# Layer 0 sums normalised rows per node and relation ahead of the relation matrices; every record scatter pass runs in the first part

## The edit

Layer 0 now sums before it multiplies. The table holds only the normalised rows (6272 of them, written in 7 batches). A gathered tile is multiplied by a one-hot matrix of 128 columns, one for each of 8 nodes and 16 relations that begin at the tile's first node. Each tile's sum is no longer gathered in PSUM over 11 tiles: it is added by itself, 128 x 256 values, into a ring in SBUF that holds three blocks of 2048 keys. When a block of nodes is complete, 32 matmuls multiply the keys of each relation with its matrix and sum them in PSUM, and ScalarE zeroes the block in the ring. The second dense product of a block is written to DRAM beside the base row, so that rows of 512 values are read back in the selection. The step overlaps the sums of step i with the matrices of block i-1 and the dense part of block i-2. All 49 scatter passes run in the first part; nothing is kept back. The keys are made once, between the first two passes. The expert weights are loaded once the last block is multiplied.

```diff
-    table0 = nc.dram_tensor("table0", (NPAD * RELS, D), F32, kind="Internal").ap()
+    table0 = nc.dram_tensor("table0", (NPAD, D), F32, kind="Internal").ap()
     table1 = nc.dram_tensor("table1", (NPAD, D), F32, kind="Internal").ap()
-    base_d = nc.dram_tensor("base_d", (NPAD, D), F32, kind="Internal").ap()
+    base_d = nc.dram_tensor("base_d", (NPAD, 2, D), F32, kind="Internal").ap()
...
+            sp.dma_start(norm_all.rearrange("p (g t) -> p g t", t=TG),
+                         norm0.rearrange("g p t -> p g t")).then_inc(s_rn, 16)
...
+            sp.wait_ge(d0["trans"], BLOCKS)
+            sp.dma_start(ew1_sb, ew1.rearrange("e (k p) n -> p e k n", p=P)).then_inc(s_ew, 16)
+            sp.dma_start(ew2_sb, ew2.rearrange("e (c p) n -> p e c n", p=P)).then_inc(s_ew, 16)
...
-                    sp.dma_start(bbuf[t % 2], rows(base_d, t)).then_inc(m_in[t % 2], 16)
+                    sp.dma_start(bbuf[t % 2], base_d[t * MB * P:(t + 1) * MB * P, :, :]
+                                 .rearrange("(m p) a d -> p m a d", p=P)).then_inc(m_in[t % 2], 16)
...
+            def step0(i, r, folds):
                 for s in range(SLOTS):
                     wait(pool, l0["idx"][s], i + 1)
-                    wait(pool, l0["mm"][s], i)
+                    wait(pool, l0["sum"], SLOTS * UNITS * (i - 1) + UNITS * (s + 1))
                     hold(pool)
                     gather(s)
...
-            pool.wait_ge(c_rec, 4 * BLOCKS)
-            for k in range(len(LATE_PAIRS)):
-                for t in range(PASS_TILES):
-                    pool.indirect_dma_start(records, bass.IndirectOffsetOnAxis(ap=late_place[k][:, t:t + 1], axis=0),
-                                            late_rec[k][:, t, :], None).then_inc(c_late, 16)
...
-            def table_and_places(b, q, times, scattered, late=None):
-                bucket_onehots(b, 0, c_ob)
-                for c in range(T_CHUNKS):
-                    if c + 1 < NSPLIT:
-                        bucket_onehots(b, c + 1, c_ob)
-                    if c % 2 == 0:
-                        evict(b, q, times, c)
-                    if c < NSPLIT:
-                        place_split(b, c)
-                finish_pass(b, q, scattered, late)
...
+            def place_pass(i, q, scattered):
+                bucket_onehots(i, 0, c_ob)
+                for k in range(NSPLIT):
+                    if k + 1 < NSPLIT:
+                        bucket_onehots(i, k + 1, c_ob)
+                    place_split(i, k)
+                finish_pass(i, q, scattered)
...
+            def norm_batch(t):
+                xq, nq = xbuf[t % 2], nbuf[t % 2]
...
+                    dve.wait_ge(n_out[t % 2], 16 * (t // 2))
+                for m in range(MB):
+                    dve.tensor_scalar(nq[:, m, :], xq[:, m, :], mv[:, m, 0:1], rstd[:, m:m + 1],
+                                      ALU.subtract, ALU.mult).then_inc(n_h, 1)
+                dve.wait_ge(n_h, MB * (t + 1))
...
+                dve.wait_ge(s_dst, 16)
+                dve.tensor_copy(key_all[0:1, :], dst_all[0:1, :]).then_inc(w_first, 1)
...
+                    key_step(dve.tensor_copy(first_i[:, at_:at_ + n_], bank[:, 0:n_]))
+                key_step(dve.tensor_tensor(key_all, dst_all, first_i, ALU.subtract))
+                key_step(dve.tensor_reduce(ext[:, 0:1], key_all, AX_X, ALU.max))
...
+            def make_idx(i, s):
                 wait(dve, l0["rows"][s], 16 * TG * i)
-                make_idx(s)
-                dve.tensor_scalar(drel[:, s, :], eint[:, s, 2, :], gmin[:, bass.ds(SLOTS * i + s, 1)], None,
-                                  ALU.subtract).then_inc(l0["rel"][s], 1)
-                wait(dve, l0["rel"][s], i + 1)
-                wait(dve, l0["mm"][s], i)
+                dve.tensor_copy(idx[:, s, :], src_all[:, bass.ds(PASS_TILES * i + TG * s, TG)]
+                                ).then_inc(l0["idx"][s], 1)
+            def make_onehots(i, s):
+                wait(dve, l0["sum"], SLOTS * UNITS * (i - 1) + UNITS * (s + 1))
+                dve.tensor_copy(kn[:, s, :, :], key_norm[:, :, bass.ds(PASS_TILES * i + TG * s, TG)]
+                                ).then_inc(l0["kn"][s], 1)
...
+            def slot_columns(i, s):
+                dve.load(at_regs, ring_at[0:1, bass.ds(PASS_TILES * i + TG * s, TG)])
+                return [dve.snap(r, min_val=0, max_val=RING_KEYS - RELS) for r in at_regs]
+            def add_units(i, s, columns, units):
+                for u in units:
+                    dve.wait_ge(l0["sum"], SLOTS * UNITS * i + UNITS * s + u + 1)
+                    bank = ps_seg[(UNITS * s + u) % SLOTS]
+                    for t in range(2 * u, min(2 * u + 2, TG)):
+                        wait(dve, l0["add"], PASS_TILES * i + TG * s + t)
+                        cols = acc[:, :, bass.ds(columns[t], KEYS)]
+                        dve.tensor_tensor(cols, cols, bank[:, (t % 2) * KD * KEYS:(t % 2 + 1) * KD * KEYS]
+                                          .rearrange("p (k w) -> p k w", k=KD), ALU.add).then_inc(l0["add"], 1)
...
+            def node_sum(b):
+                dve.wait_ge(d0["trans"], b + 1)
                 dve.wait_ge(d0["x_in"], 16 * (b + 1))
                 wait(dve, d0["base"], b)
-                dve.tensor_tensor(z[:, 0:D], ps_t[:, 0:D], xb[:, :], ALU.add).then_inc(d0["x1"], 1)
+                dve.tensor_tensor(z[:, 0:D], ps_x[:, 0:D], xb[:, :], ALU.add).then_inc(d0["x1"], 1)
                 dve.wait_ge(d0["x1"], b + 1)
...
+            def step0(i, r, folds):
+                more = not (isinstance(i, int) and i == STEPS - 1)
+                started = not isinstance(i, int) or i >= 1
+                routed = not isinstance(i, int) or i >= 2
+                columns = slot_columns(i, 0)
+                if routed:
+                    dve.wait_ge(l0["zero"], i - 1)
+                add_units(i, 0, columns, range(UNITS))
+                if started and r % RBLOCKS == 0:
+                    fold_ring_end(i, folds)
+                if more:
+                    make_idx(i + 1, 0)
+                    make_onehots(i + 1, 0)
+                if routed:
+                    node_route(i - 2)
+                columns = slot_columns(i, 1)
+                add_units(i, 1, columns, range(UNITS))
+                if more:
+                    make_idx(i + 1, 1)
+                    make_onehots(i + 1, 1)
+                if routed:
+                    node_ffn(i - 2)
+                if started:
+                    node_sum(i - 1)
+                columns = slot_columns(i, 2)
+                add_units(i, 2, columns, range(SLOTS))
+                if started:
+                    norm_apply(d0, i - 1, z[:, 0:D], h[:, :])
+                add_units(i, 2, columns, range(SLOTS, UNITS))
+                if started:
+                    node_base(i - 1)
+                if more:
+                    make_idx(i + 1, 2)
+                    make_onehots(i + 1, 2)
...
+            def out0(b):
                 act.wait_ge(d0["base"], b + 1)
-                act.dma_start(base_d[bass.ds(b * P, P), :], base[:, :]).then_inc(d0["out"], 16)
+                act.wait_ge(d0["yw"], b + 1)
+                act.dma_start(base_d[bass.ds(b * P, P), :, :].rearrange("p a d -> p (a d)"),
+                              base2[:, :, :].rearrange("p a d -> p (a d)")).then_inc(d0["out"], 16)
...
+            def zero_block(b, r):
+                act.wait_ge(d0["trans"], b + 1)
+                slot = r % RBLOCKS
+                act.activation(acc[:, :, slot * BLOCK_KEYS:(slot + 1) * BLOCK_KEYS],
+                               zero49[:, 0:1].unsqueeze(1).broadcast_to([P, KD, BLOCK_KEYS]),
+                               ACT.Copy).then_inc(l0["zero"], 1)
+            def step0(b, r):
+                ffn0(b - 1)
+                block_std(d0, b)
+                out0(b - 1)
+                zero_block(b, r)
...
+            def sum_units(i, s):
+                pe.wait_ge(l0["rows"][s], 16 * TG * (i + 1))
+                pe.wait_ge(l0["oh"][s], i + 1)
+                for u in range(UNITS):
+                    n = UNITS * s + u
+                    if n >= SLOTS:
+                        pe.wait_ge(l0["add"], PASS_TILES * i + added_by(n - SLOTS))
+                    else:
+                        wait(pe, l0["add"], PASS_TILES * i - PASS_TILES + added_by(SLOTS * UNITS + n - SLOTS))
+                    for t in range(2 * u, min(2 * u + 2, TG)):
+                        for k in range(KD):
+                            at_ = ((t % 2) * KD + k) * KEYS
+                            ins = pe.matmul(ps_seg[n % SLOTS][:, at_:at_ + KEYS], ring[:, s, t, k * P:(k + 1) * P],
+                                            onehot[s][t], start=True, stop=True)
+                    ins.then_inc(l0["sum"], 1)
+            def transform(b, r, part):
+                slot = r % RBLOCKS
+                half = RELS // 2
+                for rel in range(half * part, half * (part + 1)):
```

(199 more changed lines are left out.)

546 lines of the change are left out of this document (194 added, 352 removed).

## The program it belongs to

```python
# x: (6250, 256) f32; src, dst, edge_type_16 (0..15): (206250,); weight: (16, 256, 256)
h = layernorm(x)
transformed = einsum('ni,rio->rno', h, weight)
msg = transformed[rel_type, src] * norm
x = x + segment_sum(msg, dst, num_segments=6250)
# layer 0, dense: w = layernorm(x) @ wr + br; the rows with the 3124 largest w get
#   x + h + w * (gelu(h @ w1 + b1) @ w2 + b2), with h = layernorm(x); the others get x + h
# layer 1, graph: side = segment_sum(edge_weight * layernorm(x)[dst], src), two 256x256 products
# layer 1, dense: 8 experts of width 512, the two best by a gate; x = x + sum
```

## Baseline

| | us |
|---|---|
| time of the kernel, median of 3 runs | 6686.46 |
| span of the profiled execution | 6695.6 |
| TensorE busy in the span | 5080.8 (76%) |
| GpSimd busy | 4808.5 (72%) |
| VectorE busy | 3394.5 (51%) |
| ScalarE busy | 1046.1 (16%) |
| window 2262 to 4110 (1848 us, gathers of layer 0): TensorE / VectorE busy | 1364.8 / 565.1 |
| the same window: granted TensorE clock, share of full speed | 0.70 |
| window 4345 to 6515 (2170 us, layer 1): TensorE busy; granted clock | 2154.7; 0.98 |

### Profiler output for the unedited kernel

One profiled execution on the slowest core, in us unless ns is written; L12 is line 12 of the kernel. 1 busy time (PEld: TensorE's weight loads), 2 busy tenths in 40 slices (PEclk: granted clock), 3 DMA queues, 4 the chain that ended last, 5 costly groups with the idle time before them and its releaser, 6 DMA issues.

```text
span 6695.6 us, 105708 instructions
## 1 busy us (share of the span) xinstructions
PE 5080.8 (76%) x31670; PEld 4266.4 (64%) x31670; DVE 3394.5 (51%) x10988; ACT 1046.1 (16%) x2751; POOL 4808.5 (72%) x4981
## 2 busy tenths in 40 slices
PE   5565565665626777777777774399999999999999
PEld 3222232222316777677777773389999999999998
DVE  8566565665642333333333334556666666666663
ACT  0000000000000111111111111012222222222223
POOL 2777777777777777777777777777777777777760
PEclk9788787888865777777777776589999999999999
DMA  2111111111123333333333332433333333333361
GB/s 111 59 55 67 55 55 55 68 55 67 55 91 103 112 112 112 113 112 112 113 112 112 112 112 55 143 113 114 114 114 109 108 109 108 109 108 109 108 96 16
DMA packets 397405, 629.55 MB, mean 94 GB/s; under 512 B 218474, under 2 KB 280946, under 8 KB 390676
## 3 DMA queue, kind: packets, MB, share of 16 engines
q0 software_dynamic: 212304, 441.24, 24.0%
q10 hardware_dynamic: 21168, 115.61, 4.3%
q1 hardware_dynamic: 163860, 71.89, 4.1%
HBM read 494.70 MB, written 133.65 MB: 94 GB/s over the span
## 4 chain that ended last, share of the span: by engine, by line
POOL 48%; PE 34%; issue 16%; DVE 1%; DMA 1%; POOLq 0%; DVEq 0%; ACT 0%; ACTq 0%; SPq 0%
POOL ring L610 22%; POOL records L588 21%; PE ps_seg L1616 11%; PE ps_y L1603 10%; PE ps_h L1594 10%; POOL records L644 2%; POOL ring L655 1%; PE ps_seg L1571 1%; PE ps_t L1635 0%; DVE onehot L710 0%; PE ps_t L1420 0%; DMA out_x<-w_sb 0%; PE ps_t L1580 0%; PE ps_seg L1511 0%; DMA records<-rec_out,place_i 0%
## 5 line engine op out<-in xcount | busy, mean ns | idle before, releaser
L610 POOL DMA_INDIRECT ring<-table,idx x1617 | 1538.7, 952 | 493.0 <-issue 490.5
L655 POOL DMA_INDIRECT ring<-table,rec_in x1536 | 1470.6, 957 | 539.2 <-issue 467.6
L588 POOL DMA_INDIRECT records<-rec_out,place_i x1452 | 1449.0, 998 | 546.3 <-issue 440.3
L1511 PE MATMUL ps_seg<-onehot,ring 128*128 128x64 f32 x6468 | 965.2, 325 | 267.2 <-DMA ring<-table,idx 267.2
L1511 PEld LDWEIGHTS ps_seg<-onehot,ring 128*128 128x128 f32 x6468 | 957.5, 240 | 277.9 <-DMA ring<-table,idx 275.4
L1616 PE MATMUL ps_seg<-onehot,ring 128*128 128x64 f32 x6144 | 772.2, 281 | 140.6 <-DMA ring<-table,rec_in 139.2
L1616 PEld LDWEIGHTS ps_seg<-onehot,ring 128*128 128x128 f32 x6144 | 757.5, 200 | 148.5 <-DMA ring<-table,rec_in 145.0
L1257 DVE TENSOR_TENSOR acc<-acc,ps_seg 128x128 f32 x1728 | 497.9, 288 | 637.7 <-PE ps_seg L1616 351.3
L1594 PEld LDWEIGHTS ps_h<-hT,arena 128*128 128x128 f32 x6272 | 760.1, 192 | 19.4 <-issue 1.7
L1594 PE MATMUL ps_h<-hT,arena 128*128 128x128 f32 x6272 | 768.1, 276 | 0.7 <-issue 0.7
L1603 PE MATMUL ps_y<-arena,hid 128*128 128x256 f32 x3136 | 765.3, 387 | 4.3 <-DVE w_sb L1230 4.3
(11 more groups left out here) (229 smaller groups left out, 5644.7 us busy)
## 6 DMA issues: line engine op xcount, KB each, us to landing
table<-arena ACTq DMA_DIRECT2D x49, 2048.0 KB, 6.6
ring<-table,idx POOLq DMA_INDIRECT x1617, 2.7
ring<-table,rec_in POOLq DMA_INDIRECT x1536
records<-rec_out,place_i POOLq DMA_INDIRECT x1452
arena<-in_ew SPq DMA_DIRECT2D x2, 4096.0 KB, 20.5
rec_in<-records SPq DMA_DIRECT2D x441, 6.0 KB, 1.8
xa<-in_x SPq DMA_DIRECT2D x49, 128.0 KB
xb<-in_x SPq DMA_DIRECT2D x49, 128.0 KB, 2.1
```

Of the source, the lines that this page charges most:

```text
L588: pool.indirect_dma_start(records, bass.IndirectOffsetOnAxis(ap=place_i[:, q, t:t + 1], axis=0), rec_out[:, q, t, :], None).then_inc(c_out ...
L610: pool.indirect_dma_start(ring[:, s, t, :], None, table0, bass.IndirectOffsetOnAxis(ap=idx[:, s, t:t + 1], axis=0)).then_inc(l0["rows"][s] ...
L655: pool.indirect_dma_start(bring[s][:, t, :], None, table1, bass.IndirectOffsetOnAxis(ap=rec_in[:, s, t, 0:1], axis=0)).then_inc(b_rows[s], 16)
L1511: ins = pe.matmul(ps_seg[s][:, k * WIN:(k + 1) * WIN], ring[:, s, t, k * P:(k + 1) * P], onehot[:, s, t, :], start=(t == 0), stop=(t == TG ...
```

## Measured

New time over old: 1.0835, so slower.

The changed kernel takes 7244.86 us, the median of 4 runs (7242.38 to 7250.24), against 6687.68 us for the kernel before (4 runs here, three of them those of the table above). The ratio is 1.0835, 95% interval 1.082 to 1.0851. It is slower by 557 us. The profiled execution's span is 7243.2 us.

What follows compares the result with a forecast made beforehand. It took GpSimd, making one indirect DMA after the other, to bind both parts of layer 0. 6686 us before, plus 215 for the order and 150 for the steps, gave 7050 us, range 6860 to 7260.

Steps and rivals of the forecast that it cites:

- the step: Gathers of layer 0: 45.5 us per step, 4.2 above GpSimd's; 49 steps add 205 us, less about 50 at full clock.
- the order: 165 kept-back scatters moved ahead of layer 0's gathers cost 215 us; the time they filled stays, with GpSimd idle.
- The first part: Scatters before layer 0's gathers: GpSimd's indirect DMAs bind it, so little of the removed 16-row table lies on the path.
- A cheaper scatter: First part: scatters without the table's writes save about 30 us, eaten by making the keys and the late zeroing.
- TensorE's work: Steps of layer 0's gathers: sums, matrices and dense part need 39 to 40 us per step, without a stall.
- VectorE's own work: Steps of layer 0's gathers: 33 adds and 33 wider one-hots take some 35 us, in turns with TensorE.
- The 50 us taken off for a full clock: Steps of layer 0's gathers: about 50 us less than the 205 us if the clock stays full.
- the time from the last gather to layer 1: Between layer 0's last gather and layer 1's first: the 220 us stay, now with GpSimd idle.

## Review

### Why the prediction was right, and what it had too small

The forecast was 7050 us with a range to 7260, slower by 365; measured were 7245, slower by 557. The direction and the places of the cost were right, the sizes were not. The time lies 15 us inside the range, and that is luck in part: the step was put too small by 178 us, the order too large by 56, and some 70 us stood in no term.

- The first part was said to be bound by GpSimd's chain of indirect DMAs, so that taking the table of 16 rows away gives nothing. That was right, and more so than stated. HBM writes fell from 133.65 to 43.74 MB and TensorE's work between 600 and 2000 us from 803 to 388 us, yet the part ended no earlier: 2210 us after, 2204 in the kernel before with only the order changed. A cheaper scatter (30 us in all), eaten by the making of the keys, was forecast; no cheaper scatter shows. A scatter took 0.989 us without the table's traffic and 0.988 with it. The Trainium skill (Perfetto Trace Analysis, section DMA Instruction — SWDGE (GPSIMD)) says that the profiled window of such a DMA ends once its descriptors are written, not once the data have moved; by that rule the traffic need not show in it, and the trace agrees.
- The order was put at 215 us: 165 scatters in front, and as much idle time behind the gathers as they had filled. The mechanism was right, the size was too large. The order changed alone in the kernel before cost 159 us (6847.46 against 6688.46). The first part grew by 187 us, and the work behind the gathers took 193 us on its own where it took 222 beside scatters. With five passes kept back again in the changed kernel, 184 us came back.
- The step was forecast at 45.5 us, some 150 us in all above GpSimd's 41.3 per step. This is the term that was mis-sized: the step took 48.0 us and the gathers 2354 us where the same gathers took 2026 in the kernel before with the order alone changed, so 328 us. TensorE's work was estimated well, 39 to 40 us against 40.5. The 45.5 was not added up from parts: it left about 6 us for taking turns with VectorE, whose waits came to 7.0 us. Most of these were two stops per step, one while VectorE loaded 11 registers with column addresses (3.6 us), one while it made one-hots ahead of the first add. VectorE's own work was put at 35 us and was 25.7, so there was less of it than forecast and still more waiting. The order of this work counts and in part its amount: with the register load moved the kernel was 103 us faster, with adds half as wide 79 us. The 50 us taken off for a full clock had no working; the granted clock in the steps was 0.93, against 0.70 before, and no such gain shows.
- That the time from the last gather to layer 1 stays was nearly right by accident: 222 us before, 235 after. Against the 193 us of the order alone, the change added 42. Of these, 29 come before VectorE works on the first batch of base rows, at 4710.26 us after (147 us behind the last gather) and at 4347.47 in the kernel with only the order changed (118 us behind it). In that stretch TensorE now multiplies the last two blocks with the relation matrices, for 7.23, 7.36 and 14.32 us, the last of them this row:

```profile
4604.92 14.32 PE L1480 MATMUL ps_y<-arena,acc 128*128 128x256 f32 x64
```

These are 28.9 us in all, and with half of the products left out the time up to layer 1 was 15.1 us shorter. The other 13 us are in the batches that read the base rows, now twice as wide. The chain of waits after and then that of the kernel with only the order changed (start us, us) shows 26.5 us and 21.7 from one read to the next but one, three times in the 7 batches:

```profile
4710.26 2.86 DVE ring L1097 x7
...
4722.96 8.43 DMA ring<-base_d
...
4740.02 9.43 DMA table<-w_sb
4749.46 8.36 DMA ring<-base_d
```

```profile
4347.47 2.86 DVE ring L1115 x7
...
4360.16 6.12 DMA ring<-base_d
...
4374.91 6.89 DMA table<-ring
4381.82 5.92 DMA ring<-base_d
```

The read and the write of the table each take 2.5 us longer there. That the wider rows slow both was not tested alone.

The main cause of the 557 us, then: layer 0's matrix products and its per-tile adds were put into the steps of the gathers, where TensorE had room before (clock 0.70, work of about 31 us in 41.5) and now has a chain of 40.5 us of work and 7 us of waits. That cost 322 us of the 548 between the profiled spans. The work they replaced stood in a part that GpSimd bounds and gave nothing back. With half of the matrices left out and the register load moved to where VectorE waits anyway, the step was 41.5 us again and the kernel 344 us faster. The second cause is the order, 159 us measured alone. The rest is the products of the last two blocks, the wider base rows and 20 us at the end of layer 1. Those 20 us seem to lie between 6980 and 7090 us of the span, where VectorE stands up to 24.2 us in "issue"; the kernel with five passes kept back does not have them (2426 us for layer 1, before 2425). What makes them was not tested.

### What to carry to other kernels

Work taken away beside a chain that it doesn't hold up gains nothing, and the same work put beside another chain costs whatever that chain has not free: count both places before moving it. When a step's engines hand banks back and forth, add the waits at each hand-over to the longest engine's work; a sum of busy times that just fits does not fit. Work kept back fills a serial stretch well even if it slows what runs there: here moving 165 scatters forward made the first part some 187 us longer in both kernels, and gave back behind the gathers 29 us in one and 4 in the other.

### What the runs showed of the hardware

- Loading 11 registers from SBUF on VectorE stood in front of the next instruction for 3.6 us, as "issue" in the row of the first add. With the load moved the "issue" time at that add fell from 122.4 to 41.2 us in 1600. The Trainium skill (Runtime: NRT & Kernel Launch, section Instruction fetch mechanics) gives about 200 ns per register for the runtime's register loads, in bulk too; by that an estimate would be 2.2 us for 11. The load here is from SBUF, and its 3.6 us may hold work on the addresses, which no row shows apart; the measured 3.6 us decides.
- A sum of a tile costs TensorE hardly more with 128 columns than with 64. Before, 22 float32 matmuls of 64 columns, each with a new weight load, took 4.87 us, 0.221 us each; after, 12 with 128 columns took 2.84 us, 0.237 each. The granted clock read 1.00 in both stretches.
- The granted clock of a stretch can read full speed while the matmuls in it run as at half speed. Between 600 and 2000 us the clock's column (the last but two) reads 1.00 after and 0.80 before, in this order:

```profile
600.00:2000.00 1400.00, 387.68 (x2169) 228.62 (x2168) 661.78 (x1478) 0.00 (x0) 1068.91 (x1087) 1.00 0.02 1
```

```profile
600.00:2000.00 1400.00, 803.22 (x3498) 369.64 (x3498) 834.81 (x1900) 106.76 (x208) 1065.75 (x1067) 0.80 0.19 64
```

The same rank matmul of 98 columns in the same stretch, after and then before (busy us, mean ns):

```profile
L1432 PE MATMUL ps_y<-onehot,ones_bf 128*128 128x98 bf16 x1085 | 136.4, 284 | 0.0
```

```profile
L1474 PE MATMUL ps_y<-onehot,ones_bf 128*128 128x98 bf16 x1155 | 93.0, 209 | 0.0
```

It took 284 ns where the row reads 1.00 and 209 ns where it reads 0.80. The ends of matmuls are modelled, but their starts say the same. The matmul behind one of 490 columns starts 0.40 us later after, and 0.20 us later before (two rows each, after and then before):

```profile
1024.43 0.61 PE L1429 MATMUL ps_h<-onehot,before_bf 128*128 128x490 bf16 x1
1024.83 0.61 PE L1432 MATMUL ps_y<-onehot,ones_bf 128*128 128x98 bf16 x5
```

```profile
1002.19 0.37 PE L1471 MATMUL ps_h<-onehot,before_bf 128*128 128x490 bf16 x1
1002.39 0.39 PE L1474 MATMUL ps_y<-onehot,ones_bf 128*128 128x98 bf16 x5
```

In the kernel before the same matmul also took 0.61 us at 1519.59, in a stretch whose granted clock reads 0.50 (the lower of the two levels, 1.2 GHz), and 0.37 us at 1504.84, in one that reads 1.00 (2.4 GHz). So the changed kernel's matmuls ran here as they do at the lower level, whatever its record reads: check the record of the clock against a matmul of known length. Why the two differ was not tried.
